# A graph and attention layer on one core: the order of the second graph product, and two splits moved ahead of a layer norm

## The chip, the cores and the metric

One core of a Trainium2 chip. The metric is the device time of one launch in microseconds (us). The engines: TensorE (PE in the profile: matmuls, with its weight loads as PEld), VectorE (DVE), ScalarE (ACT), GpSimd (POOL), SyncE (SP, which here only issues DMAs). Each engine runs its own list of instructions in order and waits on semaphores.

## The reference

The input x has 1250 rows of 512. It is normalised row by row; three branches follow.

```python
xn = _layernorm(x)
x = x + gnn(xn, W1, b1, gamma, beta, W2, b2, edges) + mix(xn, Wq, ..., bo)
x = x + ffn(_layernorm(x), router_w, w1, b1, w2, b2)
```

`gnn` is two graph layers: h = agg(xn @ W1 + b1), batch norm over the rows, relu, then agg(h @ W2 + b2), where agg is a weighted sum over 20000 edges and self loops. `mix` is attention with 8 heads, whose scores are divided by the sum of the key before the softmax. `ffn` is a router (64 experts, top 2, capacity 512) whose experts share one pair of weights: gelu(xn @ w1 + b1) @ w2 + b2, times the sum of the kept gates. All in float32.

## The kernel before, in words

The rows are padded to 1280 and cut into NB = 10 blocks of 128 (`blk(b)`); the channels into KC = 4 groups of 128. Products over all rows are cut into NT = 3 column tiles (512, 512, 256). To keep float32 accuracy every matmul operand is split in a high part (rounded to fp32r, by ScalarE) and a low part (the rest, by VectorE), and a product is three matmuls: high by high, high by low, low by high. The aggregation is a matmul with the dense count matrix `CTR`, built earlier from scatters.

The work up to some 527 us (first layer norm, projections, attention, counts, output projection, most of the first aggregation) is not touched. Then, in the order of the code:

- Batch norm on VectorE, channel group by channel group: `channel_stats(c)` scales the three column tiles of group c into G (counted by the semaphore `g_done`, which also says that their PSUM banks are free) and takes statistics; `batch_norm` makes scale and bias; ScalarE writes the relu twice (`gr_hi` and G, lines 760 and 761); `relu_low(c)` (line 1151) subtracts and counts `gr_lo`.
- `h2_part(b, c)` on TensorE (line 1531): the three matmuls of block b and channel group c of h @ W2, into PSUM bank (b + 4) % 8. The last group of a block counts `h2_ps`. Banks 4 to 7 and 0 (blocks 0 to 4) are free when nine tiles of G are read, banks 1 to 3 (blocks 5 to 7) when all twelve are. Blocks 8 and 9 use the banks of blocks 0 and 1 again and so wait for `h2_b`.
- The h2 loop: VectorE adds the bias into `ht` (`h2_bias`, line 1167, counts `h2_b`), ScalarE writes `h_hi` (line 765), VectorE writes `h_lo` (`h2_low`, line 1172). `ht` has two buffers, and bias b waits for the low half of block b - 2.
- `agg2(b)` on TensorE (line 1561): ten pairs of matmuls, pair d with the high and low halves of block d. In `agg2(0)` each pair waits for `h2_lo` of its block. VectorE adds the result to x (`x2_add`, line 1198).
- `layernorm_2(b0, b1)` on VectorE: statistics, a chain of small operations for the inverse root, and `XN` (line 838). `transpose_x2(b)` on TensorE (line 1570) turns a block, into bank 2 + b % 2; ScalarE writes `x2t_hi` (line 778), VectorE `x2t_lo` (`x2t_low`, line 1203). `transpose_x2(b)` waits for the low half of block b - 2, which frees its bank.
- `logits(b)` (lines 1580 and 1582) for the router, `hidden(t, f)` (twelve matmuls, in the profile at line 1300, the helper `product`) for the first FFN product, gelu on ScalarE, `route` on VectorE, the position counts (lines 1651, 1652) and `ffn_out(b)` (lines 1608, 1611) on TensorE, `y` added on VectorE (line 1286), output DMAs.
- SyncE loads the FFN weights once `h2_ps` has counted ten (four DMAs, lines 465 to 468).

The order is written out by hand on every engine. TensorE's list around the second layer norm is: `agg2(8)`, `agg2(9)`, transposes 4 and 5, `hidden(0, 0)`, transposes 6 and 7, `hidden(0, 1)`, then logits 4 to 7 with transposes 8 and 9 between them, `hidden(1, 0)`, and so on. Semaphore waits are `wait_ge(semaphore, count)`.

Of the kernel before, what the change touches and what calls it, by code (L numbers as in the profile page):

```python
# [32 lines left out]
def gps_layer(nc, x, src, dst, W1, b1, gamma, beta, W2, b2, WqT, bq, WkT, bk, WvT, bv, WoT, bo,  # L33
              rwT, w1T, fb1, w2T, fb2, out):
    T, D = x.shape
    NB = -(-T // P)
    TP = NB * P
    LAST = T - (NB - 1) * P
    KC = D // P
# [31 lines left out]
    with ExitStack() as ctx:  # L71
# [3 lines left out]
        def sem(name):  # L75
            return ctx.enter_context(nc.semaphore(name))
# [207 lines left out]
        gr_lo = sem("gr_lo")  # L284
# [4 lines left out]
        h2_b = sem("h2_b")  # L289
# [25 lines left out]
        def blk(b):  # L315
            return slice(b * P, (b + 1) * P)
# [489 lines left out]
        def _(ve):  # L806
# [26 lines left out]
            def layernorm(b0, b1, src_of, dst_of, free, arrived, done):  # L833

                ln_stats(b0, b1, src_of, arrived)
                for b in range(b0, b1):
                    free(b)
                    V.tensor_scalar(dst_of(b), src_of(b), ln_mv[:, b, 0:1], rstd[:, b:b + 1],
                                    ALU.subtract, ALU.mult).then_inc(done, 1)
# [109 lines left out]
            for j in range(2 * NPAIR):  # L949
                f, hi, lo = QF[j % 2], QH[j % 2], QL[j % 2]  # L950
                for t, (c0, w) in enumerate(TILES):
                    n, c = NT * j + t, slice(c0, c0 + w)
# [243 lines left out]
            def x2_add(b):  # L1196
                ve.wait_ge(a2_ps, b + 1)
                V.scalar_tensor_tensor(ACC[:, b, :], PS[:, (6, 7, 0, 1)[b % 4], :], dinv[:, b:b + 1], ACC[:, b, :],
                                       ALU.mult, ALU.add).then_inc(x2_done, 1)

            def x2t_low(b):
                ve.wait_ge(x2t_hi, b + 1)
                V.tensor_tensor(X2T[1][:, :, blk(b)], PS[:, 2 + b % 2, :].rearrange("p (c t) -> p c t", c=KC),
                                X2T[0][:, :, blk(b)].bitcast(F32), ALU.subtract).then_inc(x2t_lo, 1)

            def layernorm_2(b0, b1):
                layernorm(b0, b1, lambda b: ACC[:, b, :], lambda b: XN[b % 4][:, :],
                          lambda b: ve.wait_ge(x2t_ps, b - 3) if b >= 4 else None,
                          lambda b: ve.wait_ge(x2_done, b + 1), xn2_ready)
# [21 lines left out]
            layernorm_2(4, 8)  # L1231
            x2_add(8)
            x2_add(9)
            layernorm_2(8, NB)
            for b in range(4, NB):
                x2t_low(b)
            hidden_low(0)

# [54 lines left out]
        def _(pe):  # L1293
# [235 lines left out]
            def h2_part(b, c):  # L1529
                for k, (i, j) in enumerate(((0, 0), (0, 1), (1, 0))):  # L1530
                    last = MM(PS[:, (b + 4) % 8, :], GR[i][:, c, blk(b)], W2H[j][:, c, :],  # L1531
                              start=c == 0 and k == 0, stop=c == KC - 1 and k == 2)
                if c == KC - 1:
                    last.then_inc(h2_ps, 1)

            pe.wait_ge(w2_lo, 1)
            pe.wait_ge(g_done, KC * NT - 3)
            for c in range(KC):
                pe.wait_ge(gr_lo, c + 1)
                for b in range(5):  # L1540
                    h2_part(b, c)
            pe.wait_ge(g_done, KC * NT)
            for b in range(5, NB):
                if b >= 8:
                    pe.wait_ge(h2_b, b - 7)
                for c in range(KC):
                    h2_part(b, c)

# [16 lines left out]
            def transpose_x2(b):  # L1565
                pe.wait_ge(xn2_ready, b + 1)
                if b >= 2:
                    pe.wait_ge(x2t_lo, b - 1)
                for c in range(KC):
                    last = nc.tensor.transpose(PS[:, 2 + b % 2, c * P:(c + 1) * P], XN[b % 4][:, c * P:(c + 1) * P],  # L1570
                                               ident[:, :])
                last.then_inc(x2t_ps, 1)

            def logits(b):
                pe.wait_ge(x2t_lo, b + 1)
                if b == 0:
                    pe.wait_ge(f_lo, 3)
                bank, c0 = (4, 5, 2)[b // 4], b % 4 * 2 * NE
                for c in range(KC):
                    MM(PS[:, bank, c0:c0 + 2 * NE], X2T[0][:, c, blk(b)], RW[:, c, :], start=c == 0, stop=False)  # L1580
                for c in range(KC):
                    last = MM(PS[:, bank, c0:c0 + NE], X2T[1][:, c, blk(b)], RW[:, c, 0:NE], start=False, stop=c == KC - 1)
                last.then_inc(lg_ps, 1)
# [3 lines left out]
            def hidden(t, f):  # L1587
                n, (c0, w) = FC * t + f, TILES[t]
                pe.wait_ge(x2t_lo, (c0 + w) // P)
                if n >= 3:  # L1590
                    pe.wait_ge(u_gelu, n - 2)
                else:
                    pe.wait_ge(x2_done, NB)
                product(PS[:, U_BANKS[n % 3], 0:w], [([F1[l][:, c, blk(f)] for l in range(2)],
                                                      [X2T[l][:, c, c0:c0 + w] for l in range(2)])
                                                     for c in range(KC)]).then_inc(u_ps, 1)
# [34 lines left out]
            transpose_x2(6)  # L1631
            transpose_x2(7)
            hidden(0, 1)
            for b in range(4, 8):
                logits(b)
                if b < 6:
                    transpose_x2(b + 4)
            hidden(1, 0)
            logits(8)
            logits(9)  # L1640
# [42 lines left out]
```

## Time and profile before

| | us |
|---|---|
| median of 3 runs | 687.95 (686.06 to 688.94) |
| the profiled execution's time | 684.91 |
| its span | 683.1 |
| TensorE busy | 635.3 (93% of the span) |
| VectorE busy | 518.9 (76%) |
| ScalarE busy | 363.4 (53%) |
| GpSimd busy | 372.4 (55%) |

The granted TensorE clock is a share of full speed (2.4 GHz); 0.5 is 1.2 GHz. The mean over this execution is 0.965. A busy TensorE is one with a matmul in the pipeline, so a matmul's own duration (0.39 us for 512 columns) is longer than the distance to the next one. "<-" with a line in brackets behind an idle time names what released the engine.

### The profile page before, as it was taken

Reading aid. Unit: us, or ns where it says so; the run is one execution under the profiler, and the core shown is the slowest. Engines: PE = TensorE matmul, PEld = TensorE weight load, DVE = VectorE, ACT = ScalarE, POOL = GpSimd, SP = SyncE. Lnnn points to the kernel's source line nnn. Section 1 sums busy time; section 2 is a strip of 40 time slices with the busy share of each in tenths; the row PEclk is TensorE's granted clock in tenths of the full one; section 3 lists DMA queues with packets and bytes.
Section 4 is the critical chain, followed back from the end, with each engine's and each line's share of the span. In section 5 each row is a group of like instructions: output and inputs, shape, how many; then the busy total and the mean of one; then the engine's idle time right before and its main releaser. Section 6 shows DMA issues by size and latency. Waiting matters only on the chain.

```text
span 683.1 us, 10274 instructions
## 1 busy us (share of the span) xinstructions
PE 635.3 (93%) x3731; PEld 549.4 (80%) x3731; DVE 518.9 (76%) x1195; ACT 363.4 (53%) x597; POOL 372.4 (55%) x218
## 2 busy tenths in 40 slices
PE   2994989998999999999999999998999979999897
PEld 2873878887899998999899989976787858888774
DVE  6864975533899999998999899978972976465575
ACT  3230244522798888889888888953422233210450
POOL 3146888846678877787878788862229500000000
PEclk9997999996899999999999999999999999999999
DMA  9998869798476554646464711129470000200004
GB/s 314 374 382 226 183 153 274 203 249 233 89 140 124 76 98 75 114 77 110 75 114 55 133 2 3 2 29 375 165 253 0 1 0 1 70 0 1 1 0 150
DMA packets 104230, 84.10 MB, mean 123 GB/s; under 512 B 70461, under 2 KB 83023, under 8 KB 104182
## 3 DMA queue, kind: packets, MB, share of 16 engines
q1 hardware_dynamic: 34834, 72.54, 36.1%
q0 software_dynamic: 68672, 10.23, 13.4%
q10 hardware_dynamic: 676, 0.69, 0.3%
q8 instruction: 29, 0.48, 0.3%
q14 instruction: 19, 0.16, 0.1%
HBM read 54.85 MB, written 28.24 MB: 122 GB/s over the span
## 4 chain that ended last, share of the span: by engine, by line
PE 75%; DVE 16%; issue 3%; ACT 3%; DMA 2%; SPq 1%; ACTq 0%; DVEq 0%
PE PS L1300 15%; PE PS L1375 13%; PE PS L1401 12%; PE PS L1388 12%; PE PS L1561 7%; PE PS L1495 3%; PE PS L1452 3%; PE PS L1531 3%; PE PS L1611 2%; DMA krow<-key_scratch 2%; DVE sn L973 2%; PE PS L1340 2%; DVE pt1l L981 1%; DVE key_eq L867 1%; DVE ln_st L826 1%
## 5 line engine op out<-in xcount | busy, mean ns | idle before, releaser
L525 POOL DMA_INDIRECT count_scratch<-key_val,key_idx x160 | 321.8, 2011 | 89.4 <-DMA count_scratch<-key_val,key_idx 49.1
L973 DVE TENSOR_SCALAR_CACHE_REDUCE sn<-PS,negr 128x1250 f32<-128x1250 f32 x80 | 121.5, 1519 | 19.8 <-PE PS L1375 18.9
L636 ACT ACTIVATE pr<-sn,negmax 128x1250 f32<-128x1250 f32 x80 | 106.7, 1334 | 12.3 <-DVE sn L973 11.9
L1375 PE MATMUL PS<-ks,qs 128*128 128x512 f32 (+1 forms) x480 | 108.9, 363 | 3.8 <-DVE sn L973 3.8
L1388 PE MATMUL PS<-ident,pr 128*128 128x128 f32 x800 | 104.6, 276 | 2.5 <-ACT pr L636 1.7
L1388 PEld LDWEIGHTS PS<-ident,pr 128*128 128x128 f32 x800 | 90.1, 142 | 10.0 <-ACT pr L636 2.5
L1375 PEld LDWEIGHTS PS<-ks,qs 128*128 128x128 f32 x480 | 81.5, 196 | 16.2 <-DVE sn L973 5.0
L646 ACT ACTIVATE pt1h<-PS 128x512 fp32r<-128x512 f32 x80 | 55.0, 701 | 19.6 <-PE PS L1388 19.2
L646 ACT ACTIVATE pt0h<-PS 128x512 fp32r<-128x512 f32 x80 | 55.3, 702 | 16.2 <-PE PS L1388 15.6
L981 DVE TENSOR_TENSOR pt1l<-PS,pt1h 128x512 fp32r<-128x512 f32 x80 | 62.3, 817 | 2.1 <-ACT pt1h L646 2.0
L981 DVE TENSOR_TENSOR pt0l<-PS,pt0h 128x512 fp32r<-128x512 f32 x80 | 62.1, 817 | 0.8 <-ACT pt0h L646 0.8
L1401 PE MATMUL PS<-pt1h,vs 128*128 128x256 f32 x200 | 52.5, 298 | 0.5 <-DVE pt1l L981 0.5
L1401 PE MATMUL PS<-pt0h,vs 128*128 128x256 f32 x200 | 52.6, 298 | 0.0
L1401 PE MATMUL PS<-pt0l,vs 128*128 128x256 f32 x200 | 49.4, 282 | 0.0
L1401 PE MATMUL PS<-pt1l,vs 128*128 128x256 f32 x200 | 49.3, 282 | 0.0
L1300 PE MATMUL PS<-w_h,xt_hi 128*128 128x512 f32 x80 | 34.0, 426 | 14.7 <-DVE xt_lo L895 11.4
L1495 PE MATMUL PS<-ctr,hs_hi 128*128 128x512 f32 (+1 forms) x120 | 41.5, 358 | 1.4 <-ACT ACC L711 0.9
L867 DVE SCALAR_TENSOR_TENSOR key_eq<-krow,key_pc,later 125x125 bf16<-125x125 f32 x104 | 29.2, 347 | 16.5 <-DMA krow<-key_scratch 16.5
L1495 PE MATMUL PS<-ctr,hs_lo 128*128 128x512 f32 (+1 forms) x120 | 40.8, 355 | 0.0
L1561 PE MATMUL PS<-h_hi,ctr 128*128 128x512 f32 x100 | 39.2, 392 | 0.0
L1561 PE MATMUL PS<-h_lo,ctr 128*128 128x512 f32 x100 | 39.0, 390 | 0.0
L954 DVE TENSOR_TENSOR ql<-qf,qh 128x512 fp32r<-128x512 f32 (+1 forms) x24 | 14.5, 604 | 31.5 <-ACT qh L627 31.4
(212 smaller groups left out, 1338.0 us busy)
## 6 DMA issues: line engine op xcount, KB each, us to landing
qs<-q_scratch SPq DMA_DIRECT2D x16, 640.0 KB, 6.2
count_scratch<-zeros POOLq DMA_DIRECT2D x6, 1600.0 KB, 13.1
cl<-count_scratch SPq DMA_DIRECT2D x30, 320.0 KB, 5.2
krow<-key_scratch SPq DMA_DIRECT2D x13, 500.0 KB, 5.7
v_scratch<-VV SPq DMA_DIRECT2D x10, 512.0 KB, 5.3
ks<-k_scratch SPq DMA_DIRECT2D x16, 320.0 KB, 7.0
vs<-v_scratch SPq DMA_DIRECT2D x8, 640.0 KB, 4.0
krow_half<-key_scratch SPq DMA_DIRECT2D x14, 250.0 KB, 3.7
```

Source lines behind the costliest of these rows:

```text
L525: nc.gpsimd.indirect_dma_start(out=c_dram[r], out_offset=bass.IndirectOffsetOnAxis(ap=key_idx[0:EP, c:c + 1], axis=0), in_=key_val[0:EP, c ...
L636: nc.scalar.activation(PR[i % 2][:, 0:T], SN[i % 2][:, :], ACT.Exp, scale=-1.0, bias=negmax[:, i % 2:i % 2 + 1], accum_out=rowsum[:, bass. ...
L646: nc.scalar.activation(PT[i // 2 % 2][0][:, b0:b1, (i % 2) * P:(i % 2 + 1) * P], pt_banks(b0, b1), ACT.Copy).then_inc(pt_hi, 1)
L867: last = V.scalar_tensor_tensor(key_eq[0:EP, i, :], krow[n % 2][0:EP, i * EP:(i + 1) * EP], key_pc[0:EP, c:c + 1], later[0:EP, 0:EP], ALU. ...
L973: V.tensor_scalar(SN[i % 2][:, :], ps_flat[:, 0:T], negr[:, bass.ds(g, 1)], None, ALU.mult, ALU.min, accum_out=negmax[:, i % 2:i % 2 + 1]) ...
L981: V.tensor_tensor(PT[i // 2 % 2][1][:, b0:b1, q], pt_banks(b0, b1), PT[i // 2 % 2][0][:, b0:b1, q].bitcast(F32), ALU.subtract).then_inc(pt ...
L1300: last = MM(out_t, l, r, start=s == 0, stop=s == len(steps) - 1)
L1375: last = MM(PS[:, t, 0:w], QS[s][:, part, blk(i % NB)], KS[s][:, c0:c0 + w], start=part == 0, stop=part == 1)
L1388: last = nc.tensor.transpose(PS[:, 3 + b // 4, b % 4 * P:(b % 4 + 1) * P], PR[i % 2][:, blk(b)], ident[:, :])
L1401: last = MM(PS[:, 6 + k % 2, 0:2 * P], VS[k // (NB // 2)][:, b, :], PT[k % 2][part][:, b, :], start=b == 0 and part == 0, stop=b == NB - 1 ...
L1495: last = MM(PS[:, n % 8, 0:w], HS[l][:, b, c * P:(c + 1) * P], CTR[b][:, c0:c0 + w], start=b == 0 and l == 0, stop=b == NB - 1 and l == 1)
L1561: last = MM(PS[:, A2_BANKS[b % 4], :], CTR[d][:, blk(b)], H2[l][:, d, :], start=d == 0 and l == 0, stop=d == NB - 1 and l == 1)
```

## The change

On TensorE the second product takes the first two channel groups of blocks 0 to 4, then of blocks 5 to 7 (after the wait for all of G), then groups 2 and 3 for all eight blocks, and then blocks 8 and 9. On VectorE the low halves of blocks 4 and 5 are written before the layer norm of blocks 8 and 9 instead of after it. On TensorE transposes 8 and 9 both stand behind the logits of blocks 4 and 5.

```diff
@@ VectorE
             layernorm_2(4, 8)
             x2_add(8)
             x2_add(9)
+            x2t_low(4)
+            x2t_low(5)
             layernorm_2(8, NB)
-            for b in range(4, NB):
+            for b in range(6, NB):
                 x2t_low(b)
             hidden_low(0)
@@ TensorE
             pe.wait_ge(g_done, KC * NT - 3)
-            for c in range(KC):
+            for c in range(2):
                 pe.wait_ge(gr_lo, c + 1)
                 for b in range(5):
                     h2_part(b, c)
             pe.wait_ge(g_done, KC * NT)
-            for b in range(5, NB):
-                if b >= 8:
-                    pe.wait_ge(h2_b, b - 7)
+            for c in range(2):
+                for b in range(5, 8):
+                    h2_part(b, c)
+            for c in range(2, KC):
+                pe.wait_ge(gr_lo, c + 1)
+                for b in range(8):
+                    h2_part(b, c)
+            for b in range(8, NB):
+                pe.wait_ge(h2_b, b - 7)
                 for c in range(KC):
                     h2_part(b, c)
@@ TensorE
             hidden(0, 1)
-            for b in range(4, 8):
-                logits(b)
-                if b < 6:
-                    transpose_x2(b + 4)
+            logits(4)
+            logits(5)
+            transpose_x2(8)
+            transpose_x2(9)
+            logits(6)
+            logits(7)
             hidden(1, 0)
```

## Rows read from the trace of the kernel before

**Rows 1.** The page, part 4: the chain that ended last, by engine.
```profile
PE 75%; DVE 16%; issue 3%; ACT 3%; DMA 2%; SPq 1%; ACTq 0%; DVEq 0%
```

**Rows 2.** The chain in order of time, from 546 us: start, duration, what.
```profile
563.03 17.31 PE PS L1531 x75
580.34 27.20 PE PS L1561 x120
...
638.62 4.34 PE PS L1300 x12
...
647.28 2.82 PE PS L1300 x12
```

**Rows 3.** Timeline of TensorE, 553 to 585 us: start, duration, line, idle before.
```profile
553.13 0.39 PE L1531 MATMUL PS<-w_hi,gr_lo 128*128 128x512 f32 x1
556.08 0.50 PE L1531 MATMUL PS<-w_hi,gr_hi 128*128 128x512 f32 x1 [2.57 <-DVE gr_lo L1151]
...
560.99 0.40 PE L1531 MATMUL PS<-w_hi,gr_lo 128*128 128x512 f32 x1
563.03 0.49 PE L1531 MATMUL PS<-w_hi,gr_hi 128*128 128x512 f32 x1 [1.64 <-DVE gr_lo L1151]
...
580.18 0.39 PE L1561 MATMUL PS<-h_hi,ctr 128*128 128x512 f32 x1
...
584.71 0.39 PE L1561 MATMUL PS<-h_hi,ctr 128*128 128x512 f32 x1
```

**Rows 4.** Timeline of VectorE, 551 to 583 us.
```profile
551.00 1.61 DVE L1134 TENSOR_TENSOR G<-PS,dinv_all 128x512 f32<-128x512 f32 x3
...
554.54 1.49 DVE L1151 TENSOR_TENSOR gr_lo<-G,gr_hi 128x1280 fp32r<-128x1280 f32 x1
...
561.48 1.49 DVE L1151 TENSOR_TENSOR gr_lo<-G,gr_hi 128x1280 fp32r<-128x1280 f32 x1 [2.87 <-ACT G L761]
...
566.99 0.69 DVE L1167 TENSOR_TENSOR ht<-PS,b_all 128x512 f32 x1 [0.48 <-PE PS L1531]
...
575.94 0.69 DVE L1167 TENSOR_TENSOR ht<-PS,b_all 128x512 f32 x1 [0.44 <-DVE h_lo L1172]
576.55 0.74 DVE L1172 SCALAR_TENSOR_TENSOR h_lo<-ht,dinv,h_hi  x1
577.97 0.69 DVE L1167 TENSOR_TENSOR ht<-PS,b_all 128x512 f32 x1 [0.68 <-PE PS L1531]
...
580.69 0.69 DVE L1167 TENSOR_TENSOR ht<-PS,b_all 128x512 f32 x1 [1.37 <-PE PS L1531]
...
582.41 0.75 DVE L1172 SCALAR_TENSOR_TENSOR h_lo<-ht,dinv,h_hi 128x512 fp32r<-128x512 f32 x1 [0.37 <-ACT h_hi L765]
```

**Rows 5.** Windows: busy time per engine (instructions), then granted clock, DMA share, GB/s.
```profile
157.59:174.66 17.07, 13.83 (x50) 11.81 (x51) 6.45 (x12) 3.77 (x6) 9.92 (x5) 0.50 0.96 225
557.00:560.00 3.00, 3.00 (x9) 2.31 (x8) 1.33 (x9) 1.35 (x1) 0.00 (x0) 0.50 0.00 0
```

**Rows 6.** Timeline of VectorE around the last layer norm.
```profile
631.88 1.28 DVE L826 BATCH_NORM_STATS2 ln_st<-ACC 128x6 f32<-128x512 f32 x2
...
636.57 1.28 DVE L1203 TENSOR_TENSOR x2t_lo<-PS,x2t_hi 128x512 fp32r<-128x512 f32 x2
```

**Rows 7.** Timeline of ScalarE in the same stretch.
```profile
631.65 1.09 ACT L778 ACTIVATE x2t_hi<-PS 128x512 fp32r<-128x512 f32 x2 [17.09 <-PE PS L1570]
```

**Rows 8.** Timeline of TensorE, 637 to 648 us.
```profile
637.40 1.23 PE L1570 MATMUL PS<-ident,xn 128*128 128x128 f32 x8 [2.29 <-DVE x2t_lo L1203]
...
642.80 0.56 PE L1580 MATMUL PS<-rw_split,x2t_hi 128*128 128x128 f32 x4
...
647.12 0.48 PE L1300 MATMUL PS<-x2t_hi,f_hi 128*128 128x512 f32 x1
```

**Rows 9.** Timeline of VectorE: the last step of the routing.
```profile
660.60 0.48 DVE L1261 TENSOR_TENSOR MR<-MR,MK 128x64 f32<-128x64 f32 x2
```

**Rows 10.** Timeline of TensorE: the first matmul of the position counts.
```profile
663.35 1.02 PE L1651 MATMUL PS<-MK,before 128*128 128x512 f32 x2
```

## The prediction

> **What bounds the kernel now.** I read the chain of work that ended last first. TensorE has three quarters of it [rows 1], so this is a TensorE program with holes, and the question for an edit is which hole it closes and what sits right behind it. Of the stretch the change touches, the chain says: from 563 us to 631 us matmuls alone, 75 of the second layer's product (`h2_part`) and then the second aggregation (`agg2`), 120 matmuls in 27.20 us, which is 0.227 us a matmul; and the same twelve matmuls of `hidden` cost 4.34 us in one place and 2.82 us in another [rows 2]. The timeline of TensorE shows the holes: 2.57 us before channel 2 of the product, 1.64 us before channel 3 [rows 3]. Both end on `gr_lo`, VectorE's low half of one channel, whose own chain (batch norm, two ScalarE passes, a subtraction) ends at 556.03 and 562.98 [rows 4] and is not touched. The third hole is 2.29 us in front of `transpose_x2(6)`, ended by `x2t_lo` [rows 8].
>
> **Edit 1, the order of `h2_part`.** Nothing is added or removed: 120 matmuls before and after, no transfer added. What changes is how many are left once the last channel arrives. Before, channels 0 and 1 of five blocks end at about 553.4, and after 563.03 there are 75 left. After: the moved wait for all twelve `g_done` comes when TensorE is at 553.4; behind it stands everything on TensorE, but the last three products of G start at 551.00 and end at 552.61 [rows 4], so it costs nothing (0.8 us of cover; if VectorE were later by more, that excess is paid in a place that still has slack). Then 18 matmuls (three blocks, two channels) of 0.227 = 4.1 us, to 557.4, past the 556.03 of channel 2; then 24 for channel 2 = 5.4 us, to 562.9, where channel 3 arrives at 562.98. So both holes are filled and channel 3 still starts at 563.03. Left are 24 + 24 matmuls = 10.9 us, to 573.9; before it was 580.18 [rows 3]. On TensorE alone that is 6.2 us.
>
> I do not book 6.2, because of who comes next. `agg2(0)` needs block d's low half for its d-th pair of matmuls, and those come from a loop on VectorE and ScalarE: bias, high half, low half. Its biases start at 566.99 (block 2) and 575.94 (block 7), so 1.79 us a block, and in that stretch no block waits for TensorE; the low half of the block before starts 0.61 us after a bias and takes 0.74 [rows 4]. Only blocks 8 and 9 waited (577.97 and 580.69, released by TensorE). With TensorE early they follow at the loop's pace: biases at 577.73 and 579.52. From the last bias to the start of the last low half it was 582.41 - 580.69 = 1.72 us [rows 4], so that starts at 581.24 and ends at 581.99. The low halves end at: block 5 575.5, block 6 577.3, block 7 579.1, block 8 580.9, block 9 582.0. TensorE starts `agg2(0)` at 573.9, does blocks 0 to 5 without a wait (2.7 us, to 576.6), then waits 0.7, 1.3, 1.35 and 0.7 us, and ends block 9 at 582.6. Before, `agg2(0)` was over at 584.71 [rows 3]. So of 6.2 us, 4.1 turn into four new waits and 2.1 are left. The bounds on this term are 6.2 (the loop were not in the way) and 0.
>
> The four waits have a second price. After the hole of 2.57 us the clock fell: from 557 to 560 us 0.50 was granted, the lower level, 1.2 of 2.4 GHz [rows 5]; after the 1.64 us hole 75 matmuls took 17.31 us, 0.231 each, so it did not fall [rows 2]. One such spell costs 4.34 - 2.82 = 1.5 us on twelve matmuls [rows 2]. Of the new waits none is as long as the one that passed, but four of them, 4.05 us in sum, lie within 5.4 us, and the sum is longer than the one that did not pass. I lean to a fall. Part of a spell lies under the waits and costs nothing there. Bounds: 0 (no fall, or all under the waits) and 3.0 us (two spells in a row). I take 1.2. Edit 1 then gives 2.1 - 1.2 = 0.9 us.
>
> The Trainium skill has two rules here, both in "TensorE: Matmul & The Clock Gate". Its section "HAM oscillation" blames one long idle gap; by that, with 1.35 us the longest new wait where the trace let 1.64 pass, nothing falls and edit 1 gives 2.1. Its section "A second HAM failure mode: psum-queue depth-cycling" says that many short idles between groups of matmuls make the clock swing as well; by that it falls and the sum is the one above.
>
> Also moved: the end of the product releases SyncE's loads of the FFN weights (four DMAs) 6.2 us earlier. Their readers stand behind the same h2 loop on ScalarE and VectorE, so they gain nothing and nothing waits longer.
>
> **Edit 2, `x2t_low(4)` and `(5)` ahead of `layernorm_2(8, NB)`.** Ten lows before and after; two move up past one layer norm. The hole in front of `transpose_x2(6)` is VectorE doing the layer norm from 631.88 and only then, at 636.57, the two lows [rows 6], although ScalarE's high halves of blocks 4 and 5 were there from 631.65 on, both within 1.09 us [rows 7]. After: the first low starts at about 632.2, when the first high half is written; two take 1.28, to 633.5. TensorE comes to the transposes at 637.40 - 2.29 = 635.1 [rows 8], so the wait is gone with 1.6 us to spare: -2.3 us. With it goes the low clock that followed: the twelve matmuls of `hidden(0, 1)` right behind took 4.34 where 2.82 is the full-clock price: -1.5 us [rows 2]. Together 3.8 us; bounds 2.3 (the clock falls anyway) and 3.9 (twelve matmuls at 0.227 are 2.7, not 2.82).
>
> What the layer norm pays: it starts 1.6 us later and takes 4.69 (631.88 to 636.57) [rows 6], so it ends at 638.2, and `x2t_low(6)`, which `transpose_x2(8)` waits for, ends at 638.85. TensorE gets there when? Transposes and `hidden(0, 1)` take 642.80 - 637.40 - 1.5 = 3.9 us from 635.1: 639.0; then two logits. Four logits and two transposes took 647.12 - 642.80 = 4.32 [rows 8], less 1.2 for the transposes leaves 1.55 for two logits: 640.5. So 1.7 us of slack, and the new order (two logits, two transposes, two logits) is what buys it: with one logit ahead it would be 0.9. ScalarE's gelu with its table load moves with `hidden`.
>
> Behind that all is TensorE to the end. The routing on VectorE ends at 661.08, TensorE asks for it at 663.35 [rows 9, 10]: 2.3 us of slack, and both shift together, because the routing starts from the logits.
>
> **Sum.** 0.9 + 3.8 = 4.7 us off 684.91 us, the profiled execution's own time (its span is 683.1), gives 680.2. That execution is 3.0 us below the median of the runs, 687.95; the same 4.7 off the median is 683.2 us.
>
> **Rivals.**
> A, the forecast, 683.2: edit 2 whole, edit 1 mostly eaten by the loop and a fall of the clock.
> B, the clock stays up in `agg2(0)`: 2.1 + 3.8 = 5.9, 682.0. For: no new wait is as long as the one that passed [rows 3]. Against: four in a row.
> C, the clock falls and two spells follow, 3.0 us paid after the last wait: edit 1 gives -0.9, the sum is 2.9, 685.1. For: [rows 5] has a longer one. Against: nothing waits in `agg2(1)`.
> D, the third hole comes back one step later: `x2t_low(6)` or the second `xn` late by more than the 1.7 us of slack, so that 2.3 us and the 1.5 of the clock are paid in front of `transpose_x2(8)`. Then only edit 1's 0.9 is left: 687.1. For: every instruction of that layer norm moves. Against: the slack is worked out from durations that hardly vary.
> E, slower: the low clock stays. In one stretch of this trace TensorE was held at 0.50 for 17.07 us while it waited now and again [rows 5]. If that spread from `agg2(0)` into the following ones, 17 us at half speed cost 8.5 us: 687.95 - 5.9 + 8.5 = 690.6. It decides from 11.8 us of half speed after 582.0, where its price equals the 5.9. Against: that stretch had work that barely fills the array and transfers in the way, while `agg2(1)` to `agg2(5)` run without one wait.
>
> **Chances.** A 0.49, B 0.29, C 0.13, D 0.06, E 0.03. This kernel's measurement can tell about 0.5%, 3.4 us, from no change. A and B are faster by more, less a little for the scatter of the runs (2.9 us between lowest and highest) and with a part of C; D and most of C are within; E is slower. That makes faster 0.79, same 0.18, slower 0.03. The range takes B whole, C nearly, and 1.5 us of scatter: 680.3 to 686.0.
>
> **What would show it.** Edit 1: in the timeline of TensorE no wait over 0.5 us between 546.5 and 573; the first matmul of `agg2` (line of the h_hi, ctr product) 6 us earlier; then waits on `h_lo`, four of them, in its first twenty matmuls; VectorE's biases 1.79 us apart to the last; `agg2(1)` only 2.1 us earlier, or 1 with a granted clock of 0.5 near 582. Edit 2: no wait on `x2t_lo` ahead of the third pair of transposes, granted clock 1.0 in `hidden(0, 1)`, 11 us instead of 15 from the first matmul of `hidden(0, 0)` to that of `hidden(1, 0)`. I am wrong if the h2 loop runs faster once TensorE is ahead, if `transpose_x2(8)` waits, or if a wait appears ahead of the position counts.

## The result, and the profile after

The changed kernel takes 682.88 us in the median of 22 runs (680.53 to 685.84), the kernel before 688.04 (683.31 to 699.25). The ratio is 0.9941, 95% interval 0.9926 to 0.9957: 4.1 us faster, between 3.0 and 5.1. Two slow runs of the kernel before (695.51 and 699.25) are left out of the ratio, so it is not the quotient of the two medians. The forecast was 683.2 us, which is 4.7 us faster.

The profiled execution of the changed kernel has a span of 682.3 us, against 683.1. Spans compare badly here: in this execution the last `gr_lo` is finished at 567.13, in the one of before at 562.97 [rows 4], 4.2 us of lateness from work that the change does not touch. So all times below are also given from the end of the last `gr_lo` on ("on the tail clock"). The tail was 120.1 us in the first profile of before and is 115.2 after, 5.0 less; in a second profile of before (below) it was 118.5, which makes it 3.3 less.

The timeline of VectorE after, the lines that answer to [rows 4]:

```profile
555.16 1.61 DVE L1134 TENSOR_TENSOR G<-PS,dinv_all 128x512 f32<-128x512 f32 x3
...
558.70 1.49 DVE L1151 TENSOR_TENSOR gr_lo<-G,gr_hi 128x1280 fp32r<-128x1280 f32 x1
...
565.64 1.49 DVE L1151 TENSOR_TENSOR gr_lo<-G,gr_hi 128x1280 fp32r<-128x1280 f32 x1 [2.87 <-ACT G L761]
...
580.12 0.69 DVE L1167 TENSOR_TENSOR ht<-PS,b_all 128x512 f32 x1 [0.44 <-DVE h_lo L1172]
580.72 0.74 DVE L1172 SCALAR_TENSOR_TENSOR h_lo<-ht,dinv,h_hi  x1
581.90 0.69 DVE L1167 TENSOR_TENSOR ht<-PS,b_all 128x512 f32 x1 [0.44 <-DVE h_lo L1172]
...
583.69 0.69 DVE L1167 TENSOR_TENSOR ht<-PS,b_all 128x512 f32 x1 [0.44 <-DVE h_lo L1172]
...
585.41 0.75 DVE L1172 SCALAR_TENSOR_TENSOR h_lo<-ht,dinv,h_hi 128x512 fp32r<-128x512 f32 x1 [0.36 <-ACT h_hi L765]
```

The biases (`ht`) of blocks 7, 8 and 9 are 1.78 and 1.79 us apart, and none waits for TensorE any more; before, the last two did. The timeline of TensorE after, which answers to [rows 3]:

```profile
567.19 0.50 PE L1533 MATMUL PS<-w_hi,gr_hi 128*128 128x512 f32 x1
...
578.25 0.39 PE L1569 MATMUL PS<-h_hi,ctr 128*128 128x512 f32 x1
...
581.52 0.50 PE L1569 MATMUL PS<-h_hi,ctr 128*128 128x512 f32 x1 [0.39 <-DVE h_lo L1172]
...
583.31 0.50 PE L1569 MATMUL PS<-h_hi,ctr 128*128 128x512 f32 x1 [1.05 <-DVE h_lo L1172]
...
585.10 0.50 PE L1569 MATMUL PS<-h_hi,ctr 128*128 128x512 f32 x1 [1.05 <-DVE h_lo L1172]
...
586.21 0.80 PE L1569 MATMUL PS<-h_hi,ctr 128*128 128x512 f32 x1 [0.34 <-DVE h_lo L1172]
586.81 0.63 PE L1569 MATMUL PS<-h_lo,ctr 128*128 128x512 f32 x1
587.23 0.63 PE L1569 MATMUL PS<-h_hi,ctr 128*128 128x512 f32 x1
```

The two holes are gone. Channel 3 starts at 567.19, right behind its low half; the product ends 11.1 us later (17.2 before), and `agg2(0)` then stands four times for `h_lo`. Its matmuls go from 0.39 to 0.63 us after the last wait, and the windows show why; the columns are those of [rows 5], the granted clock third from the end, here 0.50, which is 1.2 GHz:

```profile
586.20:588.90 2.70, 2.69 (x6) 2.15 (x7) 2.53 (x3) 1.58 (x3) 0.00 (x0) 0.50 0.00 0
```

The chain after, in order of time, which answers to [rows 2]:

```profile
567.19 5.79 PE PS L1533 x24
...
586.21 24.73 PE PS L1569 x102
...
635.51 3.01 PE PS L1302 x12
...
639.39 2.73 PE PS L1302 x12
...
646.47 2.85 PE PS L1302 x12
```

Of the product only 24 matmuls (channel 3 of eight blocks) are still on the path; from 573 to 586 it runs through the h2 loop instead. `hidden(0, 1)` takes 2.73 us where it took 4.34. Its neighbourhood on TensorE and VectorE, the lines that answer to [rows 8] and [rows 6]:

```profile
638.36 1.03 PE L1578 MATMUL PS<-ident,xn 128*128 128x128 f32 x8
...
643.67 1.09 PE L1578 MATMUL PS<-ident,xn 128*128 128x128 f32 x8
...
646.30 0.47 PE L1302 MATMUL PS<-x2t_hi,f_hi 128*128 128x512 f32 x1
```

```profile
635.67 1.29 DVE L1203 TENSOR_TENSOR x2t_lo<-PS,x2t_hi 128x512 fp32r<-128x512 f32 x2 [0.31 <-ACT x2t_hi L778]
636.88 1.28 DVE L826 BATCH_NORM_STATS2 ln_st<-ACC 128x6 f32<-128x512 f32 x2
...
641.56 1.28 DVE L1203 TENSOR_TENSOR x2t_lo<-PS,x2t_hi 128x512 fp32r<-128x512 f32 x2
```

No transpose waits. `transpose_x2(8)` comes at 643.67, 1.5 us after the low half it needs (641.56 + 0.64 = 642.2).

### The profile page after: what moved, and what is told of

It reads as the page before. It is cut to its first block, busy times and chain, and to the rows that moved or that the text cites. A ratio compares the mean times of both kernels' runs of the same rounds, so it can differ in the third digit from the quotient of the medians.

```text
span 682.3 us, 10274 instructions
## 1 busy us (share of the span) xinstructions
PE 634.3 (93%) x3731; PEld 546.8 (80%) x3731; DVE 519.0 (76%) x1195; ACT 363.0 (53%) x597; POOL 373.4 (55%) x218
## 3 DMA queue, kind: packets, MB, share of 16 engines
q0 software_dynamic: 68672, 10.23, 13.4%
## 4 chain that ended last, share of the span: by engine, by line
PE 75%; DVE 14%; DMA 4%; issue 3%; ACT 2%; SPq 1%; DVEq 0%; ACTq 0%
PE PS L1302 14%; PE PS L1377 13%; PE PS L1403 12%; PE PS L1390 12%; PE PS L1569 6%; PE PS L1497 3%; PE PS L1454 3%; PE PS L1533 3%; PE PS L1619 2%; DMA wraw<-in_L_gnn_W_dram 2%; DMA krow<-key_scratch 2%; DVE sn L973 2%; PE PS L1342 1%; DVE pt1l L981 1%; DVE key_eq L867 1%
## 5 line engine op out<-in xcount | busy, mean ns | idle before, releaser
L954 DVE TENSOR_TENSOR ql<-qf,qh 128x512 fp32r<-128x512 f32 (+1 forms) x24 | 14.5, 604 | 33.1 <-ACT qh L627 33.0
```

## The experiments

The last columns are read from each kernel's timeline of TensorE: from the end of the last `gr_lo` to the first matmul of `agg2(0)`, to transpose 4 (the end of `agg2`), and the stretch from `hidden(0, 0)` to `hidden(1, 0)`. Each ratio is against runs of the kernel before that ran beside that kernel (their medians: 688.04, 688.05 and 687.46 us), so it is not the quotient of two medians of this table. The three kernels that ran once beside one run of before (before again, third hole filled, agg2 waits filled; that run took 689.32) and the one with the old logits order are read by their traces alone.

| kernel | median us (runs) | ratio to before, 95% | to agg2(0) | to transpose 4 | hidden stretch |
|---|---|---|---|---|---|
| before | 688.04 (22) | | 17.2 | 68.0 | 15.0 |
| before again | 686.25 (1) | | 17.2 | 68.0 | 13.4 |
| changed | 682.88 (22) | 0.9941 (0.9926 to 0.9957) | 11.1 | 67.3 | 10.8 |
| changed again | 684.49 (12) | 0.9942 (0.9918 to 0.9966) | 11.1 | 67.4 | 10.8 |
| order alone | 687.97 (12) | 1.0007 (0.9972 to 1.0041) | 12.5 | 67.4 | 13.4 |
| lows alone | 686.01 (12) | 0.9987 (0.9956 to 1.0018) | 17.2 | 68.0 | 10.8 |
| before, loops written out | 688.23 (12) | 1.0005 (0.9973 to 1.0036) | 18.8 | 69.6 | 14.7 |
| changed, loops written out | 679.95 (7) | 0.9911 (0.9881 to 0.9942) | 11.1 | 62.3 | 10.8 |
| changed, early split of W2 | 682.40 (12) | 0.9939 (0.9910 to 0.9968) | 12.5 | 69.0 | 10.8 |
| both of these | 678.86 (6) | 0.9872 (0.9845 to 0.9899) | 11.3 | 62.5 | 10.8 |
| changed, old logits order | 684.87 (1) | | 11.1 | 67.4 | 10.8 |
| before, third hole filled | 686.33 (1) | | 17.2 | 68.1 | 13.4 |
| changed, agg2 waits filled | 685.00 (1) | | 11.1 | 66.0 | 10.8 |

The theory I took into them: the h2 loop, not TensorE, ends `agg2(0)`; the four waits let the clock fall; edit 2 removes one wait and, with it, what the clock did behind it.

**Order alone.** Edit: the diff of TensorE's second product and nothing else.

```diff
-            for c in range(KC):
+            for c in range(2):
 ...
+            for c in range(2, KC):
+                pe.wait_ge(gr_lo, c + 1)
+                for b in range(8):
+                    h2_part(b, c)
```

> Only the new order of the second product; low halves, layer norm and logits as before. Theory (the loop of bias, high half and low half sets the end of agg2(0), and its four waits let the clock fall): agg2(1) starts 1.6 to 2.2 us nearer to the last gr_lo than before; with the clock falling 0.5 to 1.5 us faster, without 2.1; the hole of 2.3 us in front of transposes 6 and 7 stays. Rival (the gain of the changed kernel comes mainly from the order, and the lows only shift a wait): 3 us or more faster.

Both missed. The rival's 3 us are outside the interval, but `agg2(1)` came only 0.7 us nearer to the last `gr_lo`, not 1.6, and no gain is seen in the time. The trace names the reason. In this execution the first matmul of the product stands 14.8 us ahead of the last `gr_lo` instead of 16.5, because TensorE had stood 7.53 us for VectorE's G, behind a long subtraction (told below). The order has filled the holes, so that lateness reaches channel 3 and all behind it: `agg2(0)` begins at 12.5 on the tail clock, not 11.1, and of edit 1's 2.0 us 0.6 are left at transpose 4. The clock did not fall in the four waits here.

**Lows alone.** Edit: VectorE's and the logits' part of the diff.

```diff
+            x2t_low(4)
+            x2t_low(5)
             layernorm_2(8, NB)
-            for b in range(4, NB):
+            for b in range(6, NB):
 ...
+            logits(4)
+            logits(5)
+            transpose_x2(8)
+            transpose_x2(9)
 ...
```

> Only the two low halves ahead of the layer norm, with the logits and transposes in the new order; the second product as before. Theory: hidden(0,0) to hidden(1,0) takes 10.8 us instead of 15.0, 3.8 to 4.3 us faster as a whole, most of what the changed kernel gains. Rival (the two edits share one gain, as the clock has to fall somewhere): under 2.5 us faster.

The stretch is 10.8 us as expected. The time says 0.9 us faster, at most 3.0: less than the 3.8 to 4.3. The measured 0.9 is what the rival said ("under 2.5"), but its interval reaches past that, and the rival's reason isn't shown by it: the expected figure took 15.0 us as what the stretch costs before, and it is not always that, as the next execution shows.

**Before again.** No edit.

> The kernel before, another look. Theory: in front of transposes 6 and 7 the same hole of 2.3 us; whether the clock falls behind it differs from execution to execution, so hidden(0,0) to hidden(1,0) is 15.0 us with a fall and 13.4 without. Rival (that hole always brings a fall): 15.0.

The theory's case without a fall. The hole is there, the clock stays up, and the stretch is 13.4 us. The chain of this execution against [rows 2], same twelve matmuls:

```profile
641.53 2.76 PE PS L1300 x12
...
648.60 2.83 PE PS L1300 x12
```

and its TensorE in front of them, the hole as in [rows 8]:

```profile
640.30 1.23 PE L1570 MATMUL PS<-ident,xn 128*128 128x128 f32 x8 [2.28 <-DVE x2t_lo L1203]
```

Order alone, which keeps the hole, had 13.4 too; the kernel before with its loops written out, which keeps it as well (2.27 us), had a fall and 14.7. So edit 2 gives 2.6 us in every execution read here, and 1.3 to 1.6 more only in those in which the clock would have fallen: two of four. I booked the 1.5 as certain.

**Third hole filled.** Ten matmuls in the hole of the kernel before.

```diff
             hidden(0, 0)
+            for k in range(10):
+                MM(PS[:, 7, :], F1[0][:, 0, blk(0)], X2T[0][:, 0, 0:512], start=True, stop=True)
             transpose_x2(6)
```

> The kernel before with ten matmuls of 512 columns put in the hole in front of transposes 6 and 7 (2.3 us); they write a bank that is rewritten before it is read. Theory (the hole costs twice, as a wait and through the clock): the wait shrinks to nearly nothing, the clock stays up, hidden(0,1) takes 2.8 us and hidden(0,0) to hidden(1,0) about 13.4 us, against 15.0 with a fall. Rival (the low clock of that place has another cause): it falls all the same.

13.4 us and a clock of 1.00, as expected. But the kernel before beside it had 13.4 unfilled, so this run alone doesn't separate the two; it fits the theory and no more.

**agg2 waits filled.** Matmuls in the four waits of `agg2(0)` of the changed kernel.

```diff
                     if b == 0:
+                        for k in range((0, 0, 0, 0, 0, 0, 2, 5, 5, 2)[d]):
+                            if d == 6 and k == 0:
+                                pe.wait_ge(h2_b, 4)
+                            MM(PS[:, 7, :], CTR[0][:, blk(0)], H2[0][:, 0, :], start=True, stop=True)
                         pe.wait_ge(h2_lo, d + 1)
```

> The changed kernel with 2, 5, 5 and 2 matmuls of 512 columns put in the four waits of agg2(0), into a bank that is rewritten before it is read. Theory (the clock's fall costs 0.8 to 1.3 us on top of the waits): the clock stays up, and from the last gr_lo to the first matmul of transpose 4 it is 66.0 to 66.4 us, against 67.3 with the fall and 68.0 before. Rival (the fillers push the real matmuls back as much as the clock gives): 67 us or more.

Transpose 4 comes at 66.0, and the window over the last waits shows the full clock:

```profile
585.00:590.00 5.00, 5.00 (x21) 3.38 (x20) 4.02 (x7) 3.85 (x6) 0.00 (x0) 1.00 0.13 51
```

1.3 to 1.4 us come back against the two executions of the changed kernel. The loop still sets the end of `agg2(0)` (the last low half ends at 19.0 with and without the filling), so this is the price of the fall by itself. Two more traces give it again: order alone and the early split of W2 (below) have the last low half at 20.4 both, the first without a fall and the second with one, and transpose 4 at 67.4 and 69.0, 1.6 us apart. Edit 1 on an undisturbed start is worth 68.0 - 66.0 = 2.0 us, less 1.3 with a fall. Of five executions with these four waits unfilled the clock fell in four; of the three without them (this one and the two kernels with the loops written out) it fell in none.

**Changed, loops written out.** This tells the loop's pace from the clock.

```diff
-            with ve.Fori(2, NB) as b:
+            for b in range(2, NB):
 ...
-            with act.Fori(0, NB) as b:
+            for b in range(NB):
```

> The changed kernel with the two hardware loops around bias, high half and low half of the second product (VectorE and ScalarE) written out, nothing else. VectorE's idle 0.44 us a block goes with the loop's own instructions, so a block takes about 1.35 instead of 1.79 us. Theory (the loop sets the end of agg2(0)): its last low half ends about 3.5 us earlier, the four waits shrink under 0.3 us each, the clock stays up, and the kernel is 4 to 5.5 us faster than the changed one, 8 to 10 than the one before. Rival (the rest of the order's gain was lost to the clock or to the early FFN loads, not to the loop's pace): 0 to 1 us against the changed one.

VectorE in this kernel, three lines that stand for eight blocks, and the last two low halves:

```profile
573.41 0.69 DVE L1167 TENSOR_TENSOR ht<-PS,b_all 128x512 f32<-128x512 f32 x1
574.02 0.74 DVE L1172 SCALAR_TENSOR_TENSOR h_lo<-ht,dinv,h_hi 128x512 fp32r<-128x512 f32 x1
574.79 0.69 DVE L1167 TENSOR_TENSOR ht<-PS,b_all 128x512 f32<-128x512 f32 x1
...
578.17 1.62 DVE L1172 SCALAR_TENSOR_TENSOR h_lo<-ht,dinv,h_hi 128x512 fp32r<-128x512 f32 x2
```

A block takes 1.38 us and not 1.79. The last low half ends at 15.3 on the tail clock (19.0 in the changed kernel), no matmul of `agg2` waits over 0.3 us, the clock stays up, and transpose 4 comes 5.0 us earlier. The tail is 110.1 us against 115.2. The time is 0.9911 of before, where the changed kernel has 0.9941: 2.1 us less, with intervals that overlap, so these times alone don't show the gain. The last pair below does: with the early split of W2 in both, the loops written out take the ratio from 0.9939 (0.9910 to 0.9968) to 0.9872 (0.9845 to 0.9899), intervals that don't overlap, 4.6 us. The rival is out: the loop's own instructions held the rest of edit 1. Of the 5.0 us at transpose 4, 3.7 are the loop (66.0 with the waits filled, 62.3 here) and 1.3 are the clock.

**Before, loops written out.** The same edit on the kernel before.

> The kernel before with the same two loops written out. Theory: there TensorE sets the pace of the last two blocks, so a faster loop changes nothing: within 0.5 us of before. Rival (the loop's own instructions cost time wherever they stand): 2 us or more faster.

1.0005, interval 0.9973 to 1.0036: no gain of 2 us or more. The loop is faster here too (biases 1.38 us apart while nothing holds them), but blocks 6 to 9 each stand 1.37 us for TensorE.

The trace shows two things more, for the profiled execution (697.31 us) was one in which TensorE was late, as in order alone: the product started 15.0 us ahead of the last `gr_lo`, not 16.5.

```profile
566.42 0.50 PE L1531 MATMUL PS<-w_hi,gr_hi 128*128 128x512 f32 x1 [1.08 <-DVE gr_lo L1151]
...
573.36 0.50 PE L1531 MATMUL PS<-w_hi,gr_hi 128*128 128x512 f32 x1 [3.25 <-DVE gr_lo L1151]
...
574.37 0.63 PE L1531 MATMUL PS<-w_hi,gr_hi 128*128 128x512 f32 x1
```

The first hole shrinks from 2.57 to 1.08 us and channel 3 still starts right behind its low half, so with the order of before the lateness is absorbed. But the clock fell behind the second hole (0.50 granted from 574 to 577 us), and `agg2(0)` came at 18.8 instead of 17.2. In lows alone a hole of 3.22 us at the same place brought no fall. So the order of before runs a risk of its own, of 1.6 us, that edit 1 takes away; the forecast had no term for it.

**Changed, old logits order.** The interleaving of before on top of both edits.

```diff
-            logits(4)
-            logits(5)
-            transpose_x2(8)
-            transpose_x2(9)
-            logits(6)
-            logits(7)
+            for b in range(4, 8):
+                logits(b)
+                if b < 6:
+                    transpose_x2(b + 4)
```

> The changed kernel with logits and transposes in the order of before (one logit, transpose 8, one logit, transpose 9, two logits). Theory: transpose 8 is asked for 0.8 us earlier, and the low half it waits for was 1.5 us ahead, so no wait appears and hidden(0,0) to hidden(1,0) stays at 10.8 us within 0.2; the new order buys nothing. Rival (the later layer norm needs the new order): a wait of 0.5 us or more in front of transpose 8.

10.8 us, no wait: transpose 8 starts 0.6 us behind the low half that it needs. The new order of the logits buys nothing here, though it costs nothing.

**Changed again; early split of W2; both.** The scatter made me look upstream. In order alone VectorE's subtraction over all of W2 (the low half `w_lo`, line 1127) ran from 526.12 for 14.44 us; in the profile of before it takes 2.64 us. The two engines in that execution, VectorE and then GpSimd:

```profile
526.12 14.44 DVE L1127 TENSOR_TENSOR w_lo<-w_raw,w_hi 128x2048 fp32r<-128x2048 f32 x1 [15.63 <-ACT w_hi L753]
```

```profile
526.00 12.41 POOL L559 TENSOR_TENSOR ACC<-ACC,bo_all 128x512 f32<-128x512 f32 x10
```

GpSimd's ten adds start 0.12 us ahead and end at 538.41; the subtraction ends at 540.56, 2.15 us later, which is about its own length. It stood behind all ten, and TensorE behind it:

```profile
541.21 0.58 PE L1495 MATMUL PS<-ctr,hs_hi 128*128 128x256 f32 x1 [7.53 <-DVE G L1134]
```

The same happened in the profiled execution of before with the loops written out: a start 0.03 us behind the adds, 14.54 us for the subtraction, 7.62 us of waiting for TensorE. These two are the only profiled executions over 690 us (692.79 and 697.31). The Trainium skill, "SBUF — State Buffer", section "SBUF: two separate sides", says that an operation of VectorE with two SBUF inputs and one of GpSimd that reads SBUF take a shared pair of ports as a lock for a whole instruction. These rows agree that VectorE stands behind GpSimd, and show more than the rule by itself: VectorE missed the gaps between all ten instructions. In lows alone the subtraction, started 0.11 us behind the adds, took 3.33 us, which is about the rest of the first add (1.24 - 0.11) and its own 2.28, as the rule has it. Three kernels on one chip, with ScalarE's high half of W2 moved up:

```diff
             scaled_part(1)
+            act.wait_ge(w2_in, 32)
+            nc.scalar.activation(W2H[0][:, :, :], W2_RAW[:, :, :], ACT.Copy).then_inc(w2_hi, 1)
             scaled_part(2)
 ...
-            act.wait_ge(w2_in, 32)
-            nc.scalar.activation(W2H[0][:, :, :], W2_RAW[:, :, :], ACT.Copy).then_inc(w2_hi, 1)
```

> The changed kernel once more, as the partner of the three that run beside it. Theory: part of the scatter between runs is made upstream of the change: VectorE's one subtraction over all of W2 (2.64 us in the quiet profile) takes 14.4 us where it meets GpSimd's 20 adds, and that costs the run some 7 us. In runs where it does not, 681 to 685 us; else 688 to 692.

> The changed kernel with ScalarE's high half of W2 moved from behind roots_spread to ahead of scaled_part(2); VectorE's low half then starts some 15 us earlier, before GpSimd's adds. Theory (the two engines hold each other up, by chance of the starting order): the subtraction takes 2.6 us in every execution and the runs over 687 us go; median 0 to 3 us under the changed kernel, the highest run 5 us lower. Rival (the long subtraction is a mark of a disturbed run, not its cause): the same scatter as beside it.

> The early high half of W2 and both loops of the second product written out, on top of the change. Theory: 4 to 5.5 us from the loops as before, 0 to 3 from the split; median 676 to 680 us. Rival (once the second product and agg2(0) have no holes the start of the second product binds, and the split adds nothing): equal to the unrolled kernel's 680.

The changed kernel repeats itself: 0.9942. With the early split the subtraction stands clear of GpSimd's adds and takes its shortest time:

```profile
510.59 2.28 DVE L1127 TENSOR_TENSOR w_lo<-w_raw,w_hi 128x2048 fp32r<-128x2048 f32 x1
```

Yet the ratios are the same (0.9939 and 0.9942). The highest run is 687.95 instead of 692.27, but each kernel has only one run over 687, so whether the split removes the long runs stays open. It moves the batch norm's chain 2.6 us forward, TensorE's first aggregation is then what the product waits for, and the end does not move by as much: in its trace transpose 4 is 1.6 us later on the tail clock than in the changed kernel beside it, 1.4 of it because `gr_lo` is earlier (`agg2(0)` at 12.5 and not 11.1). On top of the written-out loops it is the fastest kernel of the study: 678.86 us, 0.9872 (0.9845 to 0.9899), 8.8 us under before. Against the loops alone (0.9911) the intervals overlap, so the split's own share is not shown; against the early split alone they don't, so the loops' share is.

## Why the prediction was right, step by step

**Edit 1, TensorE's part: right.** `g_done` covered, holes filled, channel 3 right behind its low half; 11.1 us to `agg2(0)`, where 10.9 was worked out, and 6.1 us earlier than before.

**Edit 1, the loop: right.** 1.79 us a block to the last, four waits of 0.39, 1.05, 1.05 and 0.34 us where 0.7, 1.3, 1.35 and 0.7 stood. The waits were oversized by about 0.3 each: 0.16 of it because I counted a matmul's distance to the next (0.227) and the profile counts idle from the end of its 0.39, and some 0.1 because the first matmul behind a wait has 0.34 to the next. The sum does not hang on it: 2.0 us are left (waits filled), against 2.1. The loop being the bound is shown by writing it out, which brings transpose 4 forward by 5.0 us in one kernel (3.7 the loop, 1.3 the clock) and gains nothing in the other.

**The clock's fall in agg2(0): right.** It fell in four of five executions; booked 1.2, measured 1.3 to 1.6. Edit 1 came to 68.0 - 67.3 = 0.7 us; 0.9 was forecast. No wait was as long as the 1.64 us that passed. Of the two rules of the Trainium skill the one on many short idles fits these four; the fifth, order alone with the same waits, didn't fall, so what decides is not shown.

**Edit 2: right in mechanism, one term mis-sized.** Wait gone, 2.6 us instead of 2.3 (the start-up of the transposes went with it; the upper bound of 3.9 for the sum was too low, as 15.0 - 10.8 = 4.2). The clock's 1.5 us was taken as certain; it is 1.3 to 1.6 us in two of four executions and nothing in the others. The tails go with that: 5.0 us less than the profile of before with a fall, 3.3 less than the one without, and 4.1 in the runs, whose interval (3.0 to 5.1) holds both.

**What the layer norm pays: right.** Slack 1.5 us for `transpose_x2(8)`, 1.7 worked out. But the sentence that the new order of the logits buys that slack was worth nothing: with the old order 0.9 us was reckoned to be left, 0.6 were, and it was enough.

**The sum: right, in part because two terms offset.** Edit 2's wait was 0.3 us too small and its clock, over the four executions, some 0.7 too large. With the clock's part of edit 2 at half (0.8 us) the executions read here give, as an estimate, 2.6 + 0.8 for edit 2 and 0.7 to 2.0 for edit 1, so 4.1 to 5.4 us; 4.7 was forecast. Rivals B (5.9 us) and C (2.9) lie outside the interval of the runs, no wait of D appeared in front of `transpose_x2(8)`, and the low clock of E lasted some 2.7 us. Two slips in the working change nothing: by its own rows `agg2(0)` would end at 582.45, not 582.6, and B less the 1.5 us of scatter is 680.5, not 680.3.

**Not in the prediction.** The holes of the second product were also slack of 4.2 us against a late TensorE. Before, with the loops written out, an execution late by 1.6 us still had channel 3 on time. Edit 1 spends this slack: in order alone an execution late by 1.8 us at the start of the product kept 0.6 of 2.0 us. The fall behind the second hole, which edit 1 fills, is not in the prediction either.

**Open.** The two parts timed alone give 0.9 us faster and 0.5 slower, each with an interval of some 2 us to either side; their sum falls short of the 4.1 us of both together. The traces of the parts give 2.6 us or 4.2, and 0.6 with a late start; 2.6 and 0.6 lie inside those intervals, 4.2 does not (the most that lows alone allows is 3.0), and the times show none of them. What decides whether VectorE finds a gap in GpSimd's ten adds is not settled either: it started 0.11 us behind them in lows alone and took 3.33 us, and 0.12 in order alone and took 14.44.

## What to carry to other kernels

When an order of work is improved on one engine, follow the next consumer at its own pace before booking the gain: here 6.1 us became 2.0 at most because a loop on two other engines took 1.79 us a block, 0.4 of it the loop itself. Count a fall of the clock behind a wait as a chance and not as a term, and read more than one execution for it. A hole that waits on another engine is also the cushion against lateness upstream; filling it makes the time more sensitive to what comes before.

## What the runs showed of the hardware

- A hardware loop over one block on VectorE cost 0.41 us an iteration (1.79 against 1.38 written out).
- The same hole in front of `transpose_x2(6)` (2.27 to 2.29 us) was followed by the lower clock in two executions, one of them of the kernel before, and not in two others, one of them of the kernel before too. Ahead of channel 3 a hole of 3.25 us was followed by it and one of 3.22 us was not, each in one execution.
- Four waits of 0.3 to 1.1 us within some 5 us were followed by the lower clock in four of five executions, at a price of 1.3 to 1.6 us.
- A VectorE subtraction of two SBUF operands took 2.3 us clear of GpSimd and 14.4 and 14.5 us behind ten adds of GpSimd, 1.24 us each; a third started as close behind them took 3.3. VectorE's products with one operand in PSUM were not touched by the same adds in the profile after (three in 1.60 us while they ran).
